# Routing for a mixture of experts: eight-largest instructions, places by rounding, indices from an absolute copy

### What is the reference?

```python
def reference(x, ctx, Wq, bq, Wk, bk, Wv, bv, Wo, bo, router_w, w1, w2):
    x = x + cross_attention(layernorm(x), ctx, ctx)   # 16 heads of 16, 154 keys
    n = layernorm(x)
    probs = softmax(n @ router_w.T)                   # 8 experts
    vals, idx = top_k(probs, 2)
    out = zeros
    for e in range(8):
        w = sum(where(idx == e, vals, 0), axis=-1)
        out = out + w * (gelu(n @ w1[e].T) @ w2[e].T)
    return x + out                                    # x is 2 x 1024 x 256
```

### What does the change do?

- Choosing: each tile's logits go straight from PSUM into VectorE's `max` (the eight largest, in order) and `max_index` (their places), instead of a copy and two rounds of maximum, comparison, masking and minimum for each portion. The picks are then two comparisons of the index with a row of counts, and a sum.
- The last tile pair's logits are compared unscaled; GpSimd scales the eight largest afterwards, forms the shift of the last norm, and subtracts the largest.
- One exponential for each portion instead of two; the second weight is taken from the same result. The last portion's sum, reciprocal (a power of -1) and product go from VectorE to GpSimd.
- Places: the slot comes from adding and taking off a large constant, which rounds to a multiple of 128, instead of a conversion to integers, a shift and a conversion back; the slot stays in units of 128 and the lane negative.
- Indices: ScalarE copies the codes twice (absolute and signed) and TensorE moves both, so that the gather's indices are a plain copy of the first. Row 0 of `rows` is the empty one, and tokens start at row 1.
- The ranks of the last portion stand one group of one-hot products earlier in TensorE's order.

The declarations of the new and dropped buffers are left out of the diff.

```diff
@@ -30,6 +30,7 @@
...
+BY_P = float(3 * P * 2 ** 22)
@@ -40,7 +41,7 @@
     ALU, ACT, AX = mybir.AluOpType, mybir.ActivationFunctionType, mybir.AxisListType
 
 
-    rows = nc.dram_tensor("rows", [TOK + P, ROW], fp32).ap()
+    rows = nc.dram_tensor("rows", [1 + TOK, ROW], fp32).ap()
 
     qd = nc.dram_tensor("qd", [RING, 2, 32, PAIRED, PAIR], fp32).ap()
     md = nc.dram_tensor("md", [RING, 4 * PAIRED, PAIR], fp32).ap()
...
@@ -370,13 +373,12 @@
             sp.dma_start(wv_sb, wv.rearrange("(c p) n -> p c n", p=P)).then_inc(ld_v, 16)
             sp.dma_start(bv_sb[:, :], bv.unsqueeze(0).to_broadcast([P, D])).then_inc(ld_v, 16)
             sp.dma_start(before_sb[:, :], before).then_inc(ld_c, 16)
-            sp.dma_start(em8_sb[:, :], em8).then_inc(ld_c, 16)
             sp.dma_start(count_sb[:, :], count).then_inc(ld_c, 16)
             sp.dma_start(tilecode_sb[:, :], tilecode).then_inc(ld_c, 16)
             sp.dma_start(lane_sb[:, :], lane).then_inc(ld_c, 16)
 
             sp.wait_ge(zero_made, 1)
-            sp.dma_start(rows[TOK:TOK + P, :], zero[:, :]).then_inc(zero_stored, 16)
+            sp.dma_start(rows[0:1, :], zero[0:1, :]).then_inc(zero_stored, 16)
             sp.dma_start(out[TOK:TOK + P, :], zero[:, 0:D]).then_inc(zero_stored, 16)
 
             def queries(m):
@@ -423,13 +425,13 @@
                     sp.wait_ge(x1_made, 2 * (m - 1))
                     sp.dma_start(tiles_of(out, m - 2), x1[:, m % 2, :, :]).then_inc(x1_stored[m % 2], 16)
                     sp.wait_ge(xn2_made, 2 * (m - 1))
-                    sp.dma_start(tiles_of(rows, m - 2)[:, :, 0:D], xn2[:, m % 2, :, :]).then_inc(xr_stored[m % 2], 16)
+                    sp.dma_start(tiles_of(rows[1:1 + TOK, :], m - 2)[:, :, 0:D], xn2[:, m % 2, :, :]).then_inc(xr_stored[m % 2], 16)
                 if has(4):
                     queries(m + 4)
             steps(step)
             for n, part in enumerate(PORTIONS):
                 sp.wait_ge(wts_made, n + 1)
-                sp.dma_start(rows[part.start * P:part.stop * P, D:D + 2].rearrange("(t p) c -> p t c", p=P),
+                sp.dma_start(rows[1 + part.start * P:1 + part.stop * P, D:D + 2].rearrange("(t p) c -> p t c", p=P),
                              wts[:, part, :], allow_slow_non_contiguous=True).then_inc(wts_stored, 16)
             load_expert(1)
             for u in range(2):
@@ -441,6 +443,7 @@
         def _(pool):
             pool.memset(ones_bf[:, :], 1.0).then_inc(const_made, 1)
             pool.memset(half_sb[:, :], -0.5).then_inc(const_made, 1)
+            pool.memset(minus_1[:, :], -1.0).then_inc(minus_made, 1)
             pool.memset(zero[:, :], 0.0).then_inc(zero_made, 1)
             pool.memset(rw_sb[:, :, E:RW], 0.0).then_inc(rw_zeroed, 1)
             pool.memset(V_all[:, :, :], 0.0).then_inc(v_zeroed, 1)
@@ -491,6 +494,40 @@
                 pool.tensor_tensor(mv2[:, LAST % 2, i, 3:4], mv2[:, LAST % 2, i, 2:3], half_sb[:, 0:1],
                                    ALU.pow).then_inc(rstd2_made, 1)
 
+            def last_scales():
+
+                u = LAST % 2
+                for i in range(2):
+                    pool.wait_ge(rstd2_made, LAST + i + 1)
+                    pool.tensor_scalar(mv2[:, u, i, 1:2], mv2[:, u, i, 0:1], mv2[:, u, i, 3:4], -1.0,
+                                       ALU.mult, ALU.mult).then_inc(shift2_made, 1)
+                for i in range(2):
+                    pool.wait_ge(lg_made, LAST + i + 1)
+                    pool.tensor_scalar(top8[:, TILES - 2 + i, :], top8[:, TILES - 2 + i, :], mv2[:, u, i, 3:4], None,
+                                       ALU.mult).then_inc(scaled, 1)
+                pool.wait_ge(scaled, 2)
+                pool.tensor_tensor(r_a[:, PORTIONS[END], :], top8[:, PORTIONS[END], :],
+                                   top8[:, PORTIONS[END], 0:1].to_broadcast([P, TILES - PORTIONS[END].start, E]),
+                                   ALU.subtract).then_inc(r_shift, 1)
+
+            def last_weights():
+
+                part = PORTIONS[END]
+                pool.wait_ge(minus_made, 1)
+                pool.wait_ge(r_exp, END + 1)
+                for h, half in enumerate((4, 2, 1)):
+                    src = r_ex if h == 0 else r_half
+                    if h:
+                        pool.wait_ge(halved, h)
+                    pool.tensor_tensor(r_half[:, :, 0:half], src[:, part, 0:half] if h == 0 else src[:, :, 0:half],
+                                       src[:, part, half:2 * half] if h == 0 else src[:, :, half:2 * half],
+                                       ALU.add).then_inc(halved, 1)
+                pool.wait_ge(halved, 3)
+                pool.tensor_tensor(wts[:, part, 0], r_half[:, :, 0], minus_1[:, 0:1].to_broadcast([P, part.stop - part.start]),
+                                   ALU.pow).then_inc(halved, 1)
+                pool.wait_ge(halved, 4)
+                pool.tensor_tensor(wts[:, part, 1], r_ex[:, part, 1], wts[:, part, 0], ALU.mult).then_inc(wts_made, 1)
+
             def low_queries(m):
                 u = m % 2
                 pool.wait_ge(q_hi_made, m + 1)
...
@@ -576,7 +613,9 @@
                     one_hot_codes(pool, 1, 0).then_inc(pool_coded, 1)
                     for i in range(2):
                         last_rstd(i)
+                    last_scales()
                     one_hot_codes(pool, 1, 1).then_inc(pool_coded, 1)
+                    last_weights()
                     pool.wait_ge(slots_made, END + 1)
                     one_hot_codes(pool, END, 1).then_inc(pool_coded, 1)
                 if has(3):
@@ -810,14 +849,12 @@
                                ACT.Copy).then_inc(xn2T_made, 1)
 
             def shares(n):
-                act.wait_ge(r_shift, 2 * n + 1)
+                act.wait_ge(r_shift, n + 1)
                 act.activation(r_ex[:, PORTIONS[n], :], r_a[:, PORTIONS[n], :], ACT.Exp).then_inc(r_exp, 1)
-                act.wait_ge(r_shift, 2 * n + 2)
-                act.activation(r_e2[:, PORTIONS[n]], r_s[:, PORTIONS[n]], ACT.Exp).then_inc(r_exp, 1)
 
             def last_norms():
                 u = LAST % 2
-                act.wait_ge(shift2_made, 1)
+                act.wait_ge(shift2_made, 2)
                 act.wait_ge(xn2_made, 2 * LAST)
                 act.wait_ge(xr_stored[u], 16 * (LAST // 2))
                 act.wait_ge(xn2T_psum, LAST - 1)
@@ -932,9 +969,10 @@
 
 
             act.wait_ge(wts_made, len(PORTIONS))
-            act.activation(r_e2[:, 0:1], lane_sb[:, :], ACT.Gelu)
+            act.activation(ln_w[:, :], lane_sb[:, :], ACT.Gelu)
             act.wait_ge(codes_psum, 1)
-            act.activation(by_expert[:, :], codes, ACT.Copy).then_inc(by_expert_made, 1)
+            for k, func in enumerate((ACT.Abs, ACT.Copy)):
+                act.activation(by_expert[:, k, :], codes, func).then_inc(by_expert_made, 1)
             split_w2(0, 0)
             act.wait_ge(pairs_made, 1)
             read_used(act)
@@ -1116,13 +1154,6 @@
                 dve.wait_ge(x1_made, 2 * LAST + i + 1)
                 dve.bn_stats(st2[:, LAST % 2, i, :], x1[:, LAST % 2, i, :]).then_inc(st2_made, 1)
 
-            def last_shift():
-
-                u = LAST % 2
-                dve.wait_ge(rstd2_made, LAST + 2)
-                dve.scalar_tensor_tensor(mv2[:, u, :, 1], mv2[:, u, :, 0], -1.0, mv2[:, u, :, 3],
-                                         ALU.mult, ALU.mult).then_inc(shift2_made, 1)
-
             done = [0]
 
             def then(ins):
@@ -1149,8 +1180,9 @@
                                              2.0 / D, rw_sb[:, :, 0:E], ALU.mult, ALU.add).then_inc(rwc_made, 1)
                 if has(-2):
                     dve.wait_ge(lg_psum, m - 1)
-                    dve.tensor_copy(LG[:, 2 * (m - 2):2 * (m - 2) + 2, :],
-                                    logits_bank(m - 2)[:, 0:2 * RW].rearrange("p (i e) -> p i e", i=2)[:, :, 0:E]).then_inc(lg_made, 1)
+                    for i in range(2):
+                        last = top_two(2 * (m - 2) + i, logits_bank(m - 2)[:, i * RW:i * RW + E])
+                    last.then_inc(lg_made, 1)
                 if has(-1) and m < QUIET:
                     for i in range(2):
                         normalise(m - 1, i)
@@ -1175,6 +1207,7 @@
                     lanes_of(0, 0)
                 if m == LAST:
                     choose(1)
+                    shifts(1)
                     sum_up(1)
                 if has(-1):
                     for i in range(2):
@@ -1184,6 +1217,7 @@
                     ranked_consts()
                 if m == QUIET - 1:
                     choose(0)
+                    shifts(0)
                     sum_up(0)
                 if m == QUIET:
@@ -1194,36 +1228,39 @@
                     codes_of(0, 1)
                     weights(0)
 
+            def top_two(t, lg):
+
+                dve.max(top8[:, t, :], lg).then_inc(top_made, 1)
+                dve.wait_ge(top_made, t + 1)
```

(126 more changed lines are left out.)

### Where does the old version spend its time?

The page is one execution under the profiler, slowest core; times in us unless marked ns, Lnnn a source line. Parts: engine busy times, 40 slices in busy tenths (PEclk is TensorE's granted clock), DMA queues, the critical chain, the costliest instruction groups (busy, mean ns, idle before and its releaser), DMA issues.

```text
span 432.3 us, 9132 instructions
## 1 busy us (share of the span) xinstructions
PE 390.2 (90%) x2958; PEld 330.3 (76%) x2959; DVE 275.5 (64%) x641; ACT 237.9 (55%) x442; POOL 205.7 (48%) x189
## 2 busy tenths in 40 slices
PE   7877798999999998567999999999999989999991
PEld 3555575868677776436899999999999979999981
DVE  2987958656577759786966646644459875664420
ACT  1897557466455654524557456544457765744430
POOL 5957667481642323243245354264443656534322
PEclk9998999999999999959999999999999999999996
DMA  8505552543710111684555543633325743323222
GB/s 239 152 7 123 129 127 54 126 114 65 177 53 4 56 51 54 215 239 154 218 132 140 137 64 70 210 50 49 49 49 149 215 134 61 48 29 58 25 28 27
DMA packets 25305, 44.11 MB, mean 102 GB/s; under 512 B 6417, under 2 KB 19857, under 8 KB 22609
## 3 DMA queue, kind: packets, MB, share of 16 engines
q0 software_dynamic: 8320, 14.99, 19.0%
q1 hardware_dynamic: 13440, 25.79, 19.0%
q10 hardware_dynamic: 3504, 2.83, 2.1%
HBM read 30.73 MB, written 12.86 MB: 101 GB/s over the span
## 4 chain that ended last, share of the span: by engine, by line
PE 67%; DVE 10%; DMA 6%; ACT 5%; issue 5%; POOL 2%; POOLq 0%; ACTq 0%; DVEq 0%
PE ps_s L1893 21%; PE ps_t L1910 14%; PE ps_t L1913 7%; DMA result<-big,rowtok 4%; PE ps_s L1528 3%; DMA big<-rows,gtok 2%; PE ps_t L1578 2%; DVE mx L1046 2%; PE ps_c L1875 2%; PE ps_t L1575 2%; PE ps_c L1602 2%; PE ps_a L1602 2%; PE ps_c L1488 2%; PE ps_c L1605 1%; PE ps_a L1605 1%
## 5 line engine op out<-in xcount | busy, mean ns | idle before, releaser
L638 POOL DMA_INDIRECT result<-big,rowtok x38 | 63.3, 1666 | 111.9 <-DMA result<-big,rowtok 62.4
L1893 PE MATMUL ps_s<-xgT,KB 128*128 128x256 f32 x912 | 110.9, 280 | 3.0 <-DVE xgT L1399 3.0
L1893 PEld LDWEIGHTS ps_s<-xgT,KB 128*128 128x128 f32 x912 | 108.6, 188 | 4.2 <-DVE xgT L1399 1.7
L1046 DVE TENSOR_REDUCE mx<-ps_s 128x4 f32<-128x616 f32 x64 | 49.1, 797 | 26.3 <-PE ps_s L1528 26.2
L703 ACT ACTIVATE big<-ps_t 128x512 f32<-128x512 f32 x80 | 45.2, 593 | 22.2 <-PE ps_t L1578 19.6
L1910 PE MATMUL ps_t<-KB,HTb 128*128 x160 | 56.9, 397 | 0.0
L606 POOL DMA_INDIRECT big<-rows,gtok x38 | 45.3, 1192 | 22.3 <-issue 10.4
L930 ACT ACTIVATE big<-ps_t,wrow 128x256 f32<-128x256 f32 x38 | 18.1, 476 | 65.7 <-PE ps_t L1913 65.7
L1910 PE MATMUL ps_t<-KB 128*128 x144 | 51.8, 402 | 0.0
L1415 DVE TENSOR_TENSOR HTb<-big,HTb 128x512 fp32r<-128x512 f32 x40 | 27.6, 693 | 31.4 <-ACT big L922 31.2
L922 ACT ACTIVATE big<-ps_s 128x512 f32<-128x512 f32 x76 | 45.4, 597 | 0.0
(11 more groups left out here) (246 smaller groups left out, 717.9 us busy)
## 6 DMA issues: line engine op xcount, KB each, us to landing
VP<-in_wexp SPq DMA_DIRECT2D x8, 1024.0 KB, 5.5
big<-in_wexp SPq DMA_DIRECT2D x8, 1024.0 KB, 5.1
qd<-big SPq DMA_DIRECT2D x24, 128.0 KB, 2.2
KB<-qd POOLq DMA_DIRECT2D x6, 512.0 KB, 5.3
result<-x SPq DMA_DIRECT2D x8, 256.0 KB, 3.1
rows<-xn SPq DMA_DIRECT2D x8, 256.0 KB, 2.9
KB<-qd POOLq DMA_DIRECT2D x6, 256.0 KB, 6.0
XS<-in_x ACTq DMA_DIRECT2D x1, 1024.0 KB, 5.5
```

Of the source, the lines that this page charges most:

```text
L638: pool.indirect_dma_start(out, bass.IndirectOffsetOnAxis(rowtok[:, u, h:h + 1], 0), ys[:, 2 * (u % 2) + h, :], None, compute_op=ALU.add).t ...
L1046: dve.tensor_reduce(mx[:, i, :, 2 * k:2 * k + 2].rearrange("p a b -> p b a"), ps_s[n % 2][:, :, 0:2 * KEYS].rearrange("p b (h k) -> p b h ...
L1893: last = mm(ps_s[j // 4][:, j // 2 % 2, (j % 2) * PAIR:(j % 2 + 1) * PAIR], w1[:, w, k, j * P:(j + 1) * P], xgT[:, u % 2, a, k, :], start= ...
```

### How long did it take before?

| | before |
|---|---|
| time, median of 3 runs | 439.65 us (437.34 to 442.42) |
| profiled execution, own time | 434.13 us |
| its span | 432.3 us |
| TensorE busy | 390.2 us (90%) |
| VectorE busy | 275.5 us (64%) |
| ScalarE busy | 237.9 us (55%) |
| GpSimd busy | 205.7 us (48%) |
| chain that ended last | PE 67%, DVE 10%, DMA 6%, ACT 5%, issue 5%, POOL 2% |

### What did the forecast say?

Serial small VectorE instructions up to the first gather's indices were taken as the bound; indices about 3.2 us earlier, gather gain some 2.2 by stored weights, less 0.5 for attention: net 1.7 to 2.2 less, 437.6 us, range 434.2 to 441.0.

### Did it help?

Change in run time: +1.3%.

The changed kernel takes 443.31 us (median of 4 runs, 442.56 to 444.25) against 438.5 us for the one before (median of 4 as well, 436.32 to 442.42): a ratio of 1.0133 with a 95% interval of 1.0085 to 1.0182. It is slower by 1.3%, where a gain was forecast. The profiled execution took 442.56 us, with a span of 440.7 us.

A forecast was written before the change was run, and what follows sets the result against it.

The forecast's parts named there:

- The choice of experts: Last tile, from logits to picks and ranks: five short steps plus ranks on TensorE, 1.6 instead of 4.1 us, 2.5 saved.
- not waiting on GpSimd's power: Last tile's logits, ahead of the choice: they no longer wait for GpSimd's power, 0.5 us saved.
- GpSimd's power: Last portion's weights on GpSimd: one power taken as about 0.55 us.
- Places, slots and indices: Routing tail: two conversions fewer but one slot step more, 0.2 us saved; three index steps fewer, 0.7 us saved.
- Four instructions for one copy in the attention stage: Each attention step pays about 0.65 us more VectorE; TensorE waits there for the maxima, 4.1 us in all; 0.5 us given back.
- The same four instructions ahead of the last residual: At L1325 a copy of 0.17 us becomes four instructions, 0.7 us more ahead of the last residual.
- The last weights on GpSimd: Weights at about 183.7 us, stored at 187.7, later than the new indices (186.7); the gather gains only some 2.2 us.
- What the gather gains should reach the end nearly whole: Behind the first gather TensorE is busy to the end, so the gather's gain, some 2.2 us, carries through.
- The strongest way to the other side: Score matmuls wait 0.65 us in six steps; GpSimd's series holds store and last codes; no gain left, ending near 442 us.

### Why was the prediction wrong?

The main cause: the routing chain became 3.3 us shorter, as was meant, and some 11 us were lost beside it in the trace (2.5, 1.0, 5.3 and 2.4 us in four stretches). Three places carry most of it: four waits of TensorE for a PSUM bank, together 2.4 us; a load of weights whose landing sets when the first gather lands, some 4 us with the low clock that follows; and slower up-matmuls (those of the experts' first product), 2.2 us, with the buffers elsewhere. With the logits copied out as before and the load made to wait for the first rows, the kernel took 437.41 us against 438.92 (ratio 0.9982); with the large buffers at their old places too, 436.44 against 437.9 (0.9992); the changed kernel took 443.31 against 438.5 (1.0133).

- **The choice of experts, forecast 2.5 us shorter and 0.5 for not waiting on GpSimd's power: right.** From the last residual to the reading of the ranks it took 6.47 us before and 3.49 after, 3.0 less: 0.4 up to the last logits and 2.6 behind them.
- **Places, slots and indices, forecast 0.9 us shorter: 0.3.** From the ranks to the indices 7.42 us became 7.13. The instructions went, but one small step took 0.73 us instead of 0.17, since a one-hot product ran on GpSimd at that time; with the last weights back on VectorE it stood clear of the product and took 0.17. The Trainium skill, SBUF — State Buffer, "Who interferes with whom", says that VectorE and GpSimd share a pair of ports as an exclusive lock; the trace agrees, as the step ended at 184.55 us and the product at 184.53.
- **Four instructions for one copy in the attention stage, forecast 0.5 us in all: 2.5.** This is the step that failed first. The forecast looked at where TensorE waits for the maxima (4.1 us in all), and that stayed (4.0). But the copy also frees a PSUM bank that TensorE writes next. Each step held it 0.63 us longer, and TensorE waited for it four times, 2.4 us. With the logits copied out first, the stretch from the first logits to those of tile 8 took 68.19 us, as before (68.25), instead of 70.71.
- **The same four instructions ahead of the last residual, forecast 0.7 us: 1.0.** The slot's further step adds 0.2, and the norm ahead took GpSimd 3.5 us instead of 2.9, for which TensorE waited 0.2.
- **The last weights on GpSimd, forecast as a limit of the gather through their store: the wrong transfer.** In the changed kernel the store did not hold the gather, which was issued as soon after the indices as before (in one other trace, with the buffers at their old places, the store did hold it, by 0.2 us). Behind the store in the same queue stands the load of 2 MB for expert 1. It is issued at 188.0 us, 2.6 us ahead of the indices' end, where it was 4.8 us before, and so fills the DMA engines when the first rows are wanted: 6.5 us for the gather instead of 3.6. In all seven traces with the load ahead of the gather, the gather landed 0.2 to 0.7 us behind the load: at 195.8 us behind 195.2 before, at 199.4 behind 199.3 in the changed kernel; with the load behind it a gather took 3.3 to 3.4 us. So the indices came 3.3 us earlier behind the last residual, and the rows only 0.3 (19.6 us instead of 20.0).
- **What follows the late rows was at nothing in the forecast: the clock.** In the changed kernel TensorE then waits 2.8 us for the rows, is granted 1.2 GHz, and needs 5.5 us for the first 24 up-matmuls instead of 3.1. This is not the load's alone: in the old kernel with its buffers moved by 32 bytes, TensorE waited 1.2 us for a gather of 3.5 us, the granted clock averaged 0.59 and 0.55 of full speed in the two windows of 2 us that follow, and the same 24 took 4.6 us. With only the load made to wait for the rows, the stretch from the indices to the second run of 48 up-matmuls took 25.7 us instead of 30.6 (29.1 to 30.6 in four traces with the load as changed), near the 25.3 and 26.7 of two traces with the old routing: some 4 us for the load. GpSimd's power was also mis-sized: 1.37 us in the place of 0.55. Yet with the weights back on VectorE the load's second part took 11.3 us to land instead of 10.7, the stretch still took 28.8 us and the kernel 443.49 us, so GpSimd alone is not the reason; when the load lands against when the rows are wanted is. The Trainium skill, DMA: Bandwidth & Descriptors, "Issuing engines are not separate DMA queues", says that DMAs of different issuers run on the same 16 engines; the trace agrees, with the DMA share at 1.01 in the stretch where the gather waits.
- **"What the gather gains should reach the end nearly whole": wrong on both sides of it.** Ahead of it the gather gained 0.3 us and not 2.2. Behind it 48 up-matmuls take 5.75 us instead of 5.63, and over some 18 such runs that is 2.2 us. The code there is the same. Moving every buffer by the same 32 bytes changed nothing (5.63 in the old kernel, 5.75 in the changed one), and putting the large buffers exactly where they were, with the changed program, brought 5.63 back.
- **The strongest way to the other side** was named as the attention steps and GpSimd's series, near 442 us. The first was half of the truth, by another wait than the one named; the rest was not seen.

What stays open: how the loss divides in time. Against the changed kernel (1.0133) the timed runs give 0.5% for the load alone, 0.1% for the copies alone, 0.7% for the addresses alone and 1.5% for load and copies together, each within about half a per cent, which is no finer than the differences in question. In time, undoing the load and the copies was enough to end level, and the addresses added nothing that could be measured there. Which two buffers have to lie how was not tried.

### What carries over to other kernels?

An instruction that reads PSUM is also the one that frees the bank: before a copy is replaced by work straight out of PSUM, look for who writes that bank next, and price the longer hold there. When a result moves to a later time, look at what stands behind its store in the queue, for a large load can then meet the transfer that the next stage waits for. And when buffers come and go, keep the large ones where they were, or read the pace of the unchanged loops again before the rest is explained.

### What was not expected of the hardware?

- The pace of the same matmuls depends on where the large buffers lie: a run of 48 (128x256, 128x128 weights) took 5.63 us in each trace with the old places of the large buffers and 5.75 in each with the new ones, 117 against 120 ns for one (the run divided by 48), at a granted clock of 1.00.
- Finding the index of the eight largest is two instructions, 0.09 and 0.17 us, beside 0.17 for the largest themselves: for 8 values a tile costs about 0.4 us on VectorE.
- A step of 0.17 us on VectorE took as long as a GpSimd product beside it still ran: 0.73, while a reduction of 0.22 us beside the same product was not held. A shift in the chain to the indices took 0.82 us before and 0.97 after, and in both kernels it ended within 0.03 us of a GpSimd product (187.05 against 187.02, 188.60 against 188.58).
- A gather that was issued behind a load of 2 MB landed 0.2 to 0.7 us behind that load in seven traces, and took 3.5 to 6.5 us; with the load issued behind it, it took 3.3 to 3.4.
